# A graph attention layer: source rows gathered once per edge tile, and read back by tile number

## The diff under test

The source indices are loaded once, in natural order of the edge tiles, by one plain transfer in place of eight indirect ones. GpSimd gathers each of the 784 tiles once (98 groups of eight, NG), not each of the 880 tile places. `mtab` becomes `[128, 784, 264]`, by tile. A group's score share goes to a region of `alpha` that runs 104 tiles ahead; four copies on ScalarE per turn bring the pairs of tiles by tile number, read into registers, into a small ring `s_src`, and `close` adds it from there. The groups are tied to turns by `keep_turn`, the last of them at turn 102. VectorE's program for the scoring is written out turn by turn. In the sums, each turn loads four pairs of tiles by tile number, four transfers in place of one.

```diff
+NG = ET // TILES
+AHEAD = 13 * TILES
+def load_tiles(nc, eng, tile_row, q):
+    _, tiles = nc.values_load_multi_w_load_instructions(tile_row[0:1, bass.ds(q * QUAD, QUAD)], engines=[eng],
+                                                        min_val=0, max_val=ET - 2,
+                                                        skip_runtime_bounds_check_because=PLANNED)
+    return tiles
+def keep_turn(g):
+    return 2 + (g - EARLY) * 100 // (NG - 1 - EARLY) if g >= EARLY else 0
+def spread_turns():
+    turns = []
+    for q in range(NQ):
+        turn = max(q + 1, keep_turn(min(q, NG - 1)))
+        while turns.count(turn) >= 2:
+            turn += 1
+        turns.append(turn)
+    assert turns == sorted(turns) and turns[-1] < NQ + 2 and max(t - q for q, t in enumerate(turns)) <= SPREAD - 2
+    return turns
+SPREAD = 8
 # front
-            for out, table, landed in ((src_i, io["src"], fields_in[0]), (dst_i, io["dst"], fields_in[1]),
-                                       (attr, io["attr"], attr_in)):
+            for out, table, landed in ((dst_i, io["dst"], dst_in), (attr, io["attr"], attr_in)):
+            sp.dma_start(src_i, io["src"].rearrange("(j p) e -> p j e", p=SRC_ROWS)).then_inc(src_in, 16)
 # gather_rows, keep_rows
-            bass.IndirectOffsetOnAxis(ap=src[:, q * QUAD + k // 2, k % 2:k % 2 + 1], axis=0)).then_inc(gathered, 16)
+        t = g * TILES + k
+                                     bass.IndirectOffsetOnAxis(ap=src[:, t:t + 1], axis=0)).then_inc(gathered, 16)
-    act.dma_start(mtab[q, :, :], msg[:, s, :, :].rearrange("p k n -> p (k n)")).then_inc(rows_out[s], 16)
-    nc.scalar.copy(s_src[:, q * TILES * HEADS:(q + 1) * TILES * HEADS].rearrange("p (k h) -> p k h", k=TILES),
+    act.dma_start(mtab[:, g * TILES:(g + 1) * TILES, :], msg[:, s, :, :]).then_inc(rows_out[s], 16)
+    nc.scalar.copy(alpha[:, (AHEAD + g * TILES) * HEADS:(AHEAD + (g + 1) * TILES) * HEADS].rearrange(
 # score_edges_and_mix
-            for q in range(EARLY, NQ):
+            for g in range(EARLY, NG):
...
-            def keep(q, s, i):
-                for n in range(EARLY, NQ):
-                    if q == (n - EARLY) * (NQ - 1) // (NQ - EARLY):
-                        keep_rows(nc, act, n, EARLY, mtab, msg, alpha, rows_in, rows_out, collected)
+            def keep(T, s, i):
+                for g in range(EARLY, NG):
+                    if keep_turn(g) == T:
+                        keep_rows(nc, act, g, EARLY, mtab, msg, alpha, rows_in, rows_out, collected)
+            def spread_s_src(T, s, i):
+                for q in range(NQ):
+                    if turns[q] == T:
+                        tiles = load_tiles(nc, mybir.EngineType.Activation, tile_row, q)
+                        last = min(q, NG - 1)
+                        if last >= EARLY:
+                            act.wait_ge(collected, last - EARLY + 1)
+                        if q >= SPREAD:
+                            act.wait_ge(sum_step, q - SPREAD + 1)
+                        for k in range(QUAD):
+                            nc.scalar.copy(s_src[:, q % SPREAD, 2 * k:2 * k + 2, :].rearrange("p e h -> p (e h)"),
+                                           alpha[:, bass.ds((tiles[k] + AHEAD) * HEADS, 2 * HEADS)]).then_inc(spread, 1)
             pipeline(act, NQ, [(1, mix_tile(copy_qT), NM), (3, mix_tile(squares), NM), (0, relu), (0, keep),
-                               (0, fetch_cuts)], R, straight=NQ)
+                               (0, spread_s_src, NQ + 2), (0, fetch_cuts)], R, straight=NQ)
-            def close(q, s, i):
+            def close(T, s, i):
+                for q in range(NQ):
+                    if turns[q] + 2 == T:
+                        dve.wait_ge(red_ready, QUAD * (q + 1))
+                        dve.wait_ge(spread, QUAD * (q + 1))
...
+                        V.tensor_tensor(r, r, s_src[:, q % SPREAD, :, :], ALU.add).then_inc(sum_step, 1)
             pipeline(dve, NQ, [(0, onehots), (0, mix_tile(normalise_q), NM), (3, mix_tile(add_residual), NM),
-                               (2, close), (1, score), (0, find_cuts)], R, straight=EARLY + R)
+                               (0, close, NQ + 4), (1, score), (0, find_cuts)], R, straight=NQ)
 # sum_messages
-                sp.dma_start(msg[:, s, :, :].rearrange("p k n -> p (k n)"), mtab[bass.ds(q, 1), :, :].rearrange("o p n -> p (o n)")
-                             ).then_inc(rows_in[s], 16)
+                tiles = load_tiles(nc, mybir.EngineType.SP, tile_row, q)
+                for k in range(QUAD):
+                    sp.dma_start(msg[:, s, 2 * k:2 * k + 2, :], mtab[:, bass.ds(tiles[k], 2), :]).then_inc(rows_in[s], 16)
```

More of the change, by code:

```diff
@@ L56 @@
 assert RC * RANGES == 2 * NS and RANGES * RL < KEYS
+SLOTS = max(2 * NS, AHEAD + ET)
+SRC_ROWS = 112
+SRC_COLS = ET // SRC_ROWS
+assert NG * TILES == ET and SRC_ROWS * SRC_COLS == ET
+assert AHEAD >= (NT - 2) + (NT - 1) + 1
 class Pieces:
@@ L191, in moments, with front @@
     done(V.scalar_tensor_tensor(out=var[:], in0=var[:], scalar=1.0 / D, in1=half[:], op0=ALU.mult, op1=ALU.add))
-def front(nc, c, io, wall, ms, r1, x_all, hrows, htab, xTtab, xntab, wparts, src, dst_i, attr, first_node, blocks,
-          block_row, fields_in, attr_in, spare, dl, keys):
+def front(nc, c, io, wall, ms, r1, x_all, hrows, htab, xTtab, xntab, wparts, src, dst_i, attr, first_node, steps,
+          block_row, tile_row, dst_in, attr_in, spare, dl, keys):
     with ExitStack() as ctx:
@@ L212, in front @@
         att, norm1 = sb("att", [P, KC, 2 * HEADS]), sb("norm1", [P, KC])
-        small, other = (Pieces(field[:].rearrange("p n e -> p (n e)")) for field in (dl, keys))
+        small, other = (Pieces(field) for field in (dl.rearrange("p n e -> p (n e)"), keys))
         ew, ew_rest = other.take(HX)[0:4], sb("ew_rest", [4, HX])[:]
@@ L229, in front @@
         block_i, tiles_i = sb("block_i", [P, SG], I32), sb("tiles_i", [P, SG, 2], I32)
-        src_i, src_f = (pieces.take(2 * SG * P, dt).rearrange("p (j n) -> p j n", n=P) for dt in (I32, F32))
+        src_i, src_f = (pieces.take(SRC_COLS * P, dt)[0:SRC_ROWS].rearrange("p (j n) -> p j n", n=P) for dt in (I32, F32))
         xn = sb("xn", [P, R, D])
@@ L243, in front @@
         var_ready, rstd_ready, ms_ready, r1_ready = sem("var_ready"), sem("rstd_ready"), sem("ms_ready"), sem("r1_ready")
-        src_ready, src_turned = sem("src_ready"), sem("src_turned")
+        src_in, src_ready, src_turned = sem("src_in"), sem("src_ready"), sem("src_turned")
         xn_ready, xT_made, xT_ready, proj_made = sem("xn_ready"), sem("xT_made"), sem("xT_ready"), sem("proj_made")
@@ L287, in _ @@
             sp.wait_ge(blocks_ready, 1)
-            sp.dma_start(blocks.rearrange("o (g p) -> p (o g)", p=P), block_i[:],
+            sp.dma_start(steps[0:1, :].rearrange("o (g p) -> p (o g)", p=P), block_i[:],
+                         allow_slow_non_contiguous=True).then_inc(stored, 16)
+            sp.wait_ge(tiles_ready, 1)
+            sp.dma_start(steps[1:2, :].rearrange("o (g p) -> p (o g)", p=P), tiles_i[:, :, 0],
                          allow_slow_non_contiguous=True).then_inc(stored, 16)
@@ L303, in _ @@
             pipeline(sp, NT, [(0, store_xn), (1, store_xT), (2, store_h)], R)
-            sp.wait_ge(stored, 16)
-            sp.dma_start(block_row[:], blocks).then_inc(stored, 16)
+            sp.wait_ge(stored, 32)
+            sp.dma_start(block_row[:], steps[0:1, :]).then_inc(stored, 16)
+            sp.dma_start(tile_row[:], steps[1:2, :]).then_inc(stored, 16)
             for s in range(R):
@@ L310, in _ @@
                 sp.wait_ge(h_out[s], 16 * uses)
-            sp.wait_ge(stored, 32)
+            sp.wait_ge(stored, 64)
             sp.wait_ge(wparts_in, 9 * 16)
@@ L335, in _ @@
             pool.wait_ge(r1_ready, 1)
-            pool.wait_ge(fields_in[0], 2 * SG * 16)
-            pool.wait_ge(fields_in[1], 2 * SG * 16)
+            pool.wait_ge(dst_in, 2 * SG * 16)
             pool.wait_ge(attr_in, 2 * SG * 16)
@@ L454, in _ @@
             pipeline(dve, NT, [(0, normalise), (3, keep_rows_here)], R)
-            dve.wait_ge(fields_in[0], 2 * SG * 16)
+            dve.wait_ge(src_in, 16)
             V.tensor_copy(src_f, src_i).then_inc(src_ready, 1)
             dve.wait_ge(src_turned, 1)
[L458 to L461, removed]
+            for j0 in range(0, SRC_COLS, 4):
+                j1 = min(j0 + 4, SRC_COLS)
+                V.tensor_copy(src[:, j0 * SRC_ROWS:j1 * SRC_ROWS], c.ps[j0 // 4][:, 0:(j1 - j0) * SRC_ROWS])
         @block.tensor
@@ L497, in _ @@
             pe.wait_ge(src_ready, 1)
-            for j in range(2 * SG):
-                last = nc.tensor.transpose(c.ps[j // 4][:, (j % 4) * P:(j % 4 + 1) * P], src_f[:, j, :], c.ident[:])
+            for j in range(SRC_COLS):
+                lo = j % 4 * SRC_ROWS
+                last = nc.tensor.transpose(c.ps[j // 4][:, lo:lo + SRC_ROWS], src_f[:, j, :],
+                                           c.ident[0:SRC_ROWS, 0:SRC_ROWS])
```

(86 more changed lines are left out.)

## The program it belongs to

```python
h = (xn @ W.T).reshape(n, 8, 32)                      # xn = layernorm(x)
h_src, h_dst = h[src], h[dst]
alpha = einsum('ehd,hd->eh', h_src, a_src) + einsum('ehd,hd->eh', h_dst, a_dst)
enc = relu(edge_attr @ edge_W.T + edge_b).reshape(-1, 8, 32)
alpha = leaky_relu(alpha + sum(enc * h_dst, -1), 0.2)
ex = exp(alpha - segment_max(alpha, dst)[dst])
attn = ex / segment_sum(ex, dst)[dst]
gnn = segment_sum(h_src * attn[..., None], dst) + bias
x = x + gnn + mix(xn)              # mix: linear attention and RMS norm
x = x + top2_of_8_experts(layernorm(x))
```

## Where the time went without the edit

| | before |
|---|---|
| median of three | 3031.86 us |
| profiled execution | 3020.57 us, span 3018.8 us |
| PE / DVE / ACT / POOL busy | 2343.4 / 1965.8 / 894.5 / 1257.8 us |
| gathers `msg<-htab` | 880, busy 854.6 us, 152.8 to 1298.7 us |
| stores `mtab<-msg`, loads `msg<-mtab` | 110 of 1056 KB each, 5.7 and 6.0 us to landing |
| loads of `msg` in the sums | issued from 1424.8 to 1933.9 us |

### Profiler output for the unedited kernel

How to read it: one execution, slowest core, us unless ns; L and a number is a source line. 1 busy time by engine, 2 the same in 40 slices (tenths; PEclk the granted TensorE clock), 3 DMA queues, 4 the chain that set the end, 5 groups by cost and what they waited for, 6 DMA issues and landing times. The chain is left out here.

```text
span 3018.8 us, 48382 instructions
## 1 busy us (share of the span) xinstructions
PE 2343.4 (78%) x10497; PEld 1680.6 (56%) x10498; DVE 1965.8 (65%) x4281; ACT 894.5 (30%) x1962; POOL 1257.8 (42%) x1190
## 2 busy tenths in 40 slices
PE   2789476677677777651899999843399999999997
PEld 2456355555455555431666666543276767677775
DVE  6455688788698888758999898686134343434333
ACT  5345233333234333341333333310011111111111
POOL 4177577777777777720211111047212121211111
PEclk9999788889799889965999999955699999999999
DMA  6789688888998888840788888578222222222221
GB/s 169 247 263 316 214 280 275 270 267 286 279 293 273 280 276 268 246 81 33 263 278 273 274 277 277 183 243 289 63 33 35 32 34 33 34 34 34 34 32 25
DMA packets 259299, 558.05 MB, mean 185 GB/s; under 512 B 44094, under 2 KB 178283, under 8 KB 230810
## 3 DMA queue, kind: packets, MB, share of 16 engines
q1 hardware_dynamic: 178746, 287.09, 29.6%
q0 software_dynamic: 63600, 149.18, 20.5%
q10 hardware_dynamic: 16880, 121.02, 10.3%
HBM read 359.91 MB, written 197.20 MB: 185 GB/s over the span
## 5 line engine op out<-in xcount | busy, mean ns | idle before, releaser
L532 POOL DMA_INDIRECT msg<-htab,big x880 | 854.6, 971 | 354.4 <-issue 265.6
L975 PE MATMUL banks<-big,onehotT 128*128 x1760 | 539.8, 435 | 109.5 <-DVE eprod L1073 109.3
L1388 PE MATMUL banks<-msg,onehot 128*128 128x264 f32 x1760 | 463.9, 395 | 0.0
L1823 POOL DMA_INDIRECT out<-big,node x105 | 163.2, 1554 | 708.8 <-DVE big L1928 701.6
L975 PEld LDWEIGHTS banks<-big,onehotT 128*128 128x128 f32 x1760 | 341.5, 215 | 181.3 <-issue 131.8
L1073 DVE TENSOR_TENSOR eprod<-banks,enc 128x528 f32<-128x528 f32 x440 | 304.3, 705 | 176.8 <-PE banks L975 96.5
L1010 ACT ACTIVATE enc<-banks 128x528 f32<-128x528 f32 x440 | 267.9, 609 | 465.4 <-PE banks L969 322.3
L1876 PE MATMUL banks<-w,big 128*128 x1680 | 381.5, 380 | 2.4 <-DVE big L1919 2.4
L1854 PE MATMUL banks<-big 128*128 x840 | 380.6, 596 | 0.4 <-issue 0.2
L1876 PEld LDWEIGHTS banks<-w,big 128*128 128x128 f32 x1680 | 320.3, 191 | 90.9 <-issue 52.4
L1388 PEld LDWEIGHTS banks<-msg,onehot 128*128 128x128 f32 x1760 | 300.7, 190 | 69.2 <-issue 0.6
(11 more groups left out here) (322 smaller groups left out, 2632.6 us busy)
## 6 DMA issues: line engine op xcount, KB each, us to landing
mtab<-msg ACTq DMA_DIRECT2D x110, 1056.0 KB, 5.7
msg<-mtab SPq DMA_DIRECT2D x110, 1056.0 KB, 6.0
dl_all<-dlrows SPq DMA_DIRECT2D x110, 256.0 KB, 5.5
msg<-htab,big POOLq DMA_INDIRECT x880, 4.5
big<-xs SPq DMA_DIRECT2D x105, 132.5 KB, 2.1
big<-in_w1t SPq DMA_DIRECT2D x8, 1024.0 KB, 10.6
w<-in_w2t SPq DMA_DIRECT2D x8, 1024.0 KB, 12.4
att_cols<-attr_parts SPq DMA_DIRECT2D x330, 24.0 KB
```

The lines of the kernel that those rows point to most:

```text
L532: nc.gpsimd.indirect_dma_start(msg[:, slot, k, :], None, htab, bass.IndirectOffsetOnAxis(ap=src[:, q * QUAD + k // 2, k % 2:k % 2 + 1], ax ...
L975: last = nc.tensor.matmul(hdst_ps[b][:, e, :], onehotT[:, s % 2, 2 * k + e, :], hrows[:, bass.ds(blk[k], 1), :].rearrange("p o n -> p (o n)"),
L1388: last = nc.tensor.matmul(bank(mine[k]), onehot[:, s, 2 * k + e, :], msg[:, s, 2 * k + e, :], start=False, stop=(e == 1), skip_group_check ...
```

## Expected

The prediction took GpSimd's gathers to bound the scoring and TensorE the sums. From 3032 us it took 60 us off for the scoring and added 10 us for the sums: 2982 us, range 2940 to 3025 us.

## On the chip

Change in run time: -2.7%.

The kernel with the change takes 2948.56 us (median of four, 2945.82 to 2951.63) against 3032.4 us on the same chip: the ratio is 0.9725, with a 95% interval of 0.971 to 0.974. That is 84 us less. The range from 2940 to 3025 us holds it; the forecast of 2982 us is 33 us too high.

A forecast was written before the change was run, and what follows sets the result against it.

The forecast's parts named there:

- What the scoring was bound by: In the scoring, GpSimd's queue of gathers, about 1.27 us each, binds; 96 fewer make 122 us less of gathering.
- Not all of it comes back: Scoring's end by gathers: last group kept at turn 102, about 1195 us, then eight turns of 7.2 us, near 1255 us.
- ScalarE's added work: In the scoring, copies and register loads add 1 us per turn to the chain, ending near 1275 us; gain 60 us.
- The turn of 7.1 us: Scoring turn without waits for gathered rows: 951 us less 169 us, over 110 turns; 8.1 us with ScalarE's added work.
- The sums: In the sums, the same bytes in four transfers with pieces a quarter as long add 10 us; TensorE binds there.
- The front: Before the scoring, eight indirect loads fewer are worth a few us at most, likely hidden.
- The other side: Slower, chance 0.11: short pieces cost the sums 50 us, ScalarE's 1.5 us per turn or more cancels scoring's gain; about 3080 us.

## Review

### Why the direction was right and the forecast gain, 50 us of 84, too small

**What the scoring was bound by: right.** The reading was that GpSimd's queue of indirect gathers, 1.27 us each with no wait in between, sets the pace of the scoring, and that ScalarE, and with it TensorE and VectorE, wait for it. For ScalarE it holds; for VectorE it mostly doesn't (below). The main cause of the measured gain is the 96 gathers that are gone: from the first to the last gather of the scoring GpSimd took 944.1 us before (354.6 to 1298.7) and 830.3 us after (359.9 to 1190.2), 113.8 us less. With 89 gathers left out of the old kernel and nothing else changed, the time fell from 3027.3 to 2956.75 us. The Trainium skill, in "Perfetto Trace Analysis", section 'What "DMA-bound" means', names this as one of three ways to be bound by transfers: the track of the engine that issues them is solid with slices, and those slices are the making of descriptors, not the moving of data. The trace agrees: GpSimd issued a gather every 1.27 us and waited only 1.8 us for a buffer in the whole scoring, and while a gather's slice lasts 0.95 us, its rows landed 4.5 us after the issue (medians).

**Not all of it comes back: right, the size partly by luck.** The forecast put the end of the gathers' own path, the last group tied to turn 102 and eight turns after it, at about 1255 us; the scoring ended at 1250.1 us. The last group was kept at 1197.3 us where 1195 us had been forecast. The eight turns behind it were priced with a turn of 7.2 us, which is too short for the stage as a whole, but they took only 52.8 us (58 forecast). Of the 113.8 us, 27 went there: from the last gather to the last closing it was 32.9 us before and is 59.9 us now. The stage's gathers also began 5.3 us later. 113.8 - 27.0 - 5.3 gives the 81.5 us by which the scoring ends earlier in the two traces.

**ScalarE's added work: the step that failed.** The forecast put 1 us per turn of copies and register loads into the chain on top of a turn of 7.1 us, and let that, and not the gathers, end the scoring at 1275 us and cut the gain to 60 us. Both numbers were wrong. The added work is larger, 2.2 us of ScalarE per turn, but it costs next to nothing: with it taken out of the new kernel the scoring went from 881.0 to 878.6 us. Even where the gathers were thinned so that they could not hide it, it cost 874.3 - 860.6 = 13.7 us, 0.12 us per turn. In the new kernel's scoring the ReLU still waited for TensorE or VectorE in 340 of its 432 runs, 291.7 us in all. The copies and register loads had gone into such time: with them taken out, the ReLU's idle time between 500 and 1180 us grew from 229.0 to 373.0 us and the number of ReLUs stayed at 335.

**The turn of 7.1 us was wrong too.** It came from subtracting ScalarE's 169 us of waiting for rows from the stage, on the reading that TensorE and VectorE stood still with it. But in the same stretch of the old kernel, 384 to 1298 us, VectorE waited only 54.8 us for a ReLU (total, how often, longest):

```profile
DVE eprod L1073 <- ACT enc L1010: 54.8, 20, 9.3
```

It worked through most of ScalarE's waits. With 154 gathers and ScalarE's added work both gone, a turn took 7.8 us, with VectorE busy 90% of the time between 500 and 1180 us. The two errors, 0.7 us too low and 0.9 us too high, nearly cancelled, and the stage was also taken to begin at 384 us, where the first ReLU ran at 369.1 us; at 8.0 us per turn that is most of the 25 us between 1275 and 1250 us. A further 9 us of the measured gain come from the profiled execution of the old kernel being a short one: another, with only the table's layout changed, scored in 975.8 us at a total of 3030.7 us.

**The sums: the right size for a wrong reason.** They were to lose 10 us because the same bytes come in pieces a quarter as long, and they lost 11.5 us (510.0 to 521.5 us). With one transfer of whole pieces per turn they still took 518.1 us, which is within the 516.3 to 521.6 us of the kernels with four. The Trainium skill, in "Perfetto Trace Analysis", section "DMA Optimizations", advises batching small transfers into larger ones, for instance 2 KB into 4 or 8 KB, as the main step for a kernel that is DMA-bound. The DMA engines did not bind here: with pieces of 8448 bytes in place of 2112 their share fell from 0.85 to 0.79 and the time of the whole kernel did not fall. The table's layout alone cost nothing (509.8 us). What the other 8 us or more are is open.

**The front.** The eight indirect loads that were left out were put at a few us at most, likely hidden. Nothing of them shows: the first ReLU ran at 364.5, 367.5 and 369.2 us in the three traces of old kernels, and at 367.8 to 371.4 us in the five of new ones.

**The other side.** For a slower kernel the sums would have had to lose 50 us and ScalarE's work to hold the scoring where it was. ScalarE did get more than the 1.5 us per turn named as the condition, and it did not matter, because that time was not on the path.

**Open.** With 89 gathers fewer the old kernel's scoring took 899.4 us, the new kernel's with 96 fewer 881.0 us. Seven gathers are 9 us. The other 9 us or so may come from VectorE's written-out program, from the fewer stores or from the schedule of the groups; no run parts them.

### What to carry to other kernels

When one engine's queue of like instructions is full from end to end, count the instructions: here 96 redundant gathers of 1.27 us, 122 us in sum, went with 86 us less scoring in the two traces; the schedule of the last groups and the next limit, the loop of TensorE and VectorE, kept the rest. Don't subtract a wait from a stage to find what the stage takes without it; look whether the other engines stood still in it too. Here the subtraction gave 781 us, and with the wait's cause and ScalarE's added work gone the scoring took 861 us. The busy time of the next engine is a lower bound and no forecast either: VectorE's was some 770 us. Work added to an engine that itself waits in the chain costs only what doesn't fit into its waits: 2.2 us per turn cost 0.02 us beside all the gathers, and 0.12 us beside fewer.

### What had not been expected

Two limits can meet almost exactly. After the change GpSimd never waited for a store and ScalarE hardly for rows (12.3 us), and removing either limit alone brought 2.4 us (ScalarE's work) or 6.7 us (154 gathers) of scoring, while removing both brought 20.4 us (881.0 to 860.6 us).

The mean granted clock of TensorE between 500 and 1180 us rose from 0.88 to 0.92 with the change; of the two levels, 1.2 and 2.4 GHz, more of the stretch ran at the upper one. Before, TensorE stood still there for more than 5 us eight times: seven times for 5.2 to 6.7 us, while ScalarE waited for a group of gathers, and once for 13.1 us, while ScalarE issued sixteen transfers of `cuttab`. After, it did so twice, 10.6 us for the same transfers and 8.2 us behind one ScalarE instruction of 6.1 us; the stops for gathers are gone. How much of the gain comes back through the clock no run parts: TensorE's busy time over the scoring fell by 18 us (687.5 to 669.6 us), and it was not the fullest engine.
